# Sampled attention in diagonal 32-wide tiles, with the distances made by TensorE

### What does this kernel compute?

```python
off = off.reshape(Bq, Q, H, NK).transpose(0, 2, 1, 3)
...
loc_x = jnp.mod(ref + off + loc, sign_lens[:, None, None, None])
...
x0 = jnp.floor(ix)
dx = ix - x0
...
sk = 0.5 * (w0 * _gather_pad0(Kh, i0) + w1 * _gather_pad0(Kh, i1))
sv = 0.5 * (w0 * _gather_pad0(Vh, i0) + w1 * _gather_pad0(Vh, i1))
scores = jnp.einsum('bhqd,bhqkd->bhqk', Qh / math.sqrt(HD), sk)
attn = jax.nn.softmax(scores, axis=-1)
ctx = jnp.einsum('bhqk,bhqkd->bhqd', attn, sv)
```

### What does the change do?

The 16 heads become four groups of four. A partition is now a group, a query of 8 and a head of its group. Scores and values become four matmuls a block: rows and columns of one group of 32 partitions (scores), 32 columns of the 48-row window (values). The result has 4 head columns and not 16. TensorE forms the distances: positions are split into a high and a low part, transposed, and multiplied by a constant selector in fp32r, in four pieces of 480; ScalarE takes the absolute value from PSUM. The sample scores of a batch lie in PSUM. GpSimd sums six of the eight blocks, VectorE two. Positions are stored through 32 transfers and not two. The order on TensorE and ScalarE changes.

```diff
-BV = 5
+BV = 2
+HG = 4
+CG = H // HG
...
-            qblk = sn("qblk", [P, 2, 2 * QG, H])
+            qblk = sn("qblk", [P, T, HG])
+            turnx = sn("turnx", [P, 2, 4, P])
+            xrow = sn("xrow", [P, NBATCH, P], F32R)
+            picks = sn("picks", [P, KW], F32R)
...
+        PIECES = 4
+        PIECE = KW // PIECES
+        XT_BANK = [2, 3, 6, 2]
...
+        def scores5(g):
+
+            return ps[:, 7, g % 2 * 64:g % 2 * 64 + BB * NK]
...
-                sp.dma_start(xpos.rearrange("(i p) j -> p i j", p=P)[:, ts, :], xq[:, ts, :]).then_inc(s_xst, 16)
-                sp.wait_ge(s_xst, 16 * (h + 1))
+                for i in range(NTH * h, NTH * (h + 1)):
+                    for c in range(CG):
+                        sp.dma_start(xpos[i * NBLK // TT:(i + 1) * NBLK // TT, c].rearrange("n q r -> n (q r)"),
+                                     xq[:, i, c * HG * NK:(c + 1) * HG * NK]).then_inc(s_xst, 16)
+                sp.wait_ge(s_xst, 16 * NTH * CG * (h + 1))
...
+            for k in range(4):
+                some = xb[:, k * NBLK // 4:(k + 1) * NBLK // 4, :].rearrange("p (g b) k -> p g (b k)", b=BB)
+                high, low = turnx[:, k % 2, :, 0:BB * NK], turnx[:, k % 2, :, P // 2:P // 2 + BB * NK]
+                pool.wait_ge(s_xb[k], 16)
...
+                pool.tensor_copy(high.bitcast(F32R), some).then_inc(s_xh, 1)
+                pool.wait_ge(s_xh, k + 1)
+                pool.tensor_tensor(low, some, high, ALU.subtract).then_inc(s_split, 1)
...
                 for g in range(NBATCH):
-                    if g + 2 < NBATCH:
-                        pool.wait_ge(s_hw, g)
-                        distance(g + 2)
...
+            def distances(g):
+
+                if g >= 3:
+                    act.wait_ge(s_hw, g - 2)
+                for m in range(PIECES):
+                    act.wait_ge(s_dist, PIECES * g + m + 1)
+                    act.activation(hat[:, g % 3, m * PIECE:(m + 1) * PIECE], ps[:, 4 + m % 2, 0:PIECE], ACT.Abs).then_inc(s_abs, 1)
...
                         act.wait_ge(s_sub, g + 1)
-                        act.activation(sc5[:, g % 2, :], sc5[:, g % 2, :], ACT.Exp, scale=near_scale).then_inc(s_ex, 1)
+                        act.activation(scores5(g), scores5(g), ACT.Exp, scale=near_scale).then_inc(s_ex, 1)
                     if g + 2 < NBATCH:
-                        hats(g + 2)
+                        distances(g + 2)
...
-                    if g // 2 + 2 < NBATCH // 2:
-                        queries(g // 2 + 2, range(g % 2 * H // 2, (g % 2 + 1) * H // 2))
+                    if g + 2 < NBATCH:
+                        hats(g + 2)
...
-                        dve.tensor_tensor(own[:].rearrange("p (a b) q h -> p a (b q) h", a=2),
-                                          ps[:, bank:bank + 2, :].rearrange("p a (n h) -> p a n h", h=H),
-                                          la("half_rows").unsqueeze(1).unsqueeze(1).to_broadcast([P, 2, QG // 2, H]),
-                                          ALU.mult).then_inc(s_own, 1)
+                        dve.tensor_tensor(own[:], ps[:, 6, 0:QG * HG].rearrange("p (n h) -> p n h", h=HG),
+                                          la("half_rows").unsqueeze(1).to_broadcast([P, QG, HG]), ALU.mult).then_inc(s_own, 1)
...
-                    pe.wait_ge(s_sub, g - 1)
+                    pe.wait_ge(s_prod, g - 1)
                 for b in range(BB):
                     n = (g * BB + b) * QB
-                    at = g % 2 * QG + b * QB
-                    last = pe.matmul(ps[:, g % 2, b * WIN:(b + 1) * WIN], qblk[:, g // 2 % 2, at:at + QB, :].rearrange(
-                        "p q h -> p (q h)"), keyT[:, n:n + WIN], start=True, stop=True)
+                    for c in range(CG):
+                        cs = slice(c * P // CG, (c + 1) * P // CG)
+                        last = pe.matmul(ps[cs, g % 2, b * WIN:(b + 1) * WIN], qblk[cs, n:n + QB, :].rearrange("p q h -> p (q h)"),
+                                         keyT[cs, n:n + WIN], start=True, stop=True)
...
+            def distances(g):
...
+                for m in range(PIECES):
+                    if PIECES * g + m >= 2:
+                        pe.wait_ge(s_abs, PIECES * g + m - 1)
+                    pe.matmul(ps[:, 4 + m % 2, 0:PIECE], xrow[:, g, :], picks[:, m * PIECE:(m + 1) * PIECE], start=True,
+                              stop=True).then_inc(s_dist, 1)
...
-                    if g >= 2:
-                        pe.wait_ge(s_own, g - 1)
+                    if g >= 1:
+                        pe.wait_ge(s_own, g)
                     for b in range(BB):
-                        bank = 4 + 2 * (g % 2) + b // 4
-                        last = pe.matmul(ps[:, bank, (b % 4) * D:(b % 4 + 1) * D], vwin[:, g % 3, b, :],
-                                         attT[:, g % 2, b, :], start=True, stop=True)
+                        for c in range(CG):
+                            cs = slice(c * P // CG, (c + 1) * P // CG)
+                            last = pe.matmul(ps[cs, 6, b * P // CG:(b + 1) * P // CG], vwin[:, g % 3, b, cs],
+                                             attT[:, g % 2, b, cs], start=True, stop=True)
...
-                scores(2)
-                for g in range(NBATCH):
-                    turn_weights(g)
-                    if g + 3 < NBATCH:
-                        scores(g + 3)
-                    if g == NBATCH - 1:
+                pe.wait_ge(s_xts, 4)
+                for g in range(NBATCH + 2):
+                    if g + 2 < NBATCH:
+                        distances(g + 2)
+                        scores(g + 2)
+                    if g == NBATCH:
...
-                    values(g)
+                    if g >= 2:
+                        values(g - 2)
+                    if g < NBATCH:
+                        turn_weights(g)
```

More of the change, by code:

```diff
@@ L66 @@
                      ("br1", E), ("b1_0", E * FC), ("b1_1", E * FC), ("b2_1", E * FC), ("point", HK), ("head", HK),
-                     ("token", TT), ("b2_0", D), ("b3_1", D), ("base", TT), ("window", WIN), ("head_rows", H), ("half_rows", H)])
+                     ("token", TT), ("b2_0", D), ("b3_1", D), ("base", TT), ("head_rows", HG), ("half_rows", HG),
+                     ("pick", BB * NK), ("pick_window", WIN)])
 def xattn_ffn_kernel(nc, x_in, ctx_in, ctxT_in, mask_in, early_in, late_in, w1_0_in, w2_0_in, w1_1_in, w2_1_in, w3_1_in, out):
@@ L97, in xattn_ffn_kernel @@
         w2_0 = sb("w2_0", [P, E, FC, D])
-        mask = sb("mask", [4, S2 // 4], I32)
         xres = sb("xres", [P, TT, D])
@@ L148, in xattn_ffn_kernel @@
             rsum = sa("rsum", [P, TT])
+            mask = sa("mask", [4, S2 // 4], I32)
             psums, oT = xn[:].rearrange("p i d -> p (i d)"), lnT
@@ L193, in xattn_ffn_kernel @@
             vwin = sn("vwin", [WIN, 3, BB, D])
-            own = sn("own", [P, BB, QB, H])
+            own = sn("own", [P, QG, HG])
             pairs = sn("pairs", [P, BB - BV, 2, WIN])
@@ L209, in xattn_ffn_kernel @@
         vtab = nc.dram_tensor("window_values", (NV, D), F32).ap()
-        xpos = nc.dram_tensor("window_positions", (T, HK), F32).ap()
+        xpos = nc.dram_tensor("window_positions", (NBLK, CG, QB, HG * NK), F32).ap()
         in_early, in_late, in_x, in_mask = sem("in_early"), sem("in_late"), sem("in_x"), sem("in_mask")
@@ L264, in xattn_ffn_kernel @@
         s_ok, s_okn, s_flag, s_xst, s_xb = sem("ok"), sem("okn"), sem("flag"), sem("xst"), [sem(f"xb{k}") for k in range(4)]
-        s_dist, s_hat, s_qb, s_near, s_sub, s_ex, s_attn, s_hw, s_at, s_aT, s_aTs, s_av, s_own = (
-            sem(n) for n in ("dist", "hat", "qb", "near", "sub", "ex", "attn", "hw", "at", "aT", "aTs", "av", "own"))
+        s_dist, s_abs, s_hat, s_qb, s_near, s_sub, s_ex, s_attn, s_hw, s_at, s_aT, s_aTs, s_av, s_own = (
+            sem(n) for n in ("dist", "abs", "hat", "qb", "near", "sub", "ex", "attn", "hw", "at", "aT", "aTs", "av", "own"))
+        s_picks, s_split, s_xh, s_xt, s_xts = (sem(n) for n in ("picks", "split", "xh", "xt", "xts"))
         s_gt = sem("general_tile")
@@ L373, in _ @@
                 sp.wait_ge(s_near, 1)
-                sp.wait_ge(s_qb, 2 * H)
-                sp.wait_ge(s_hat, 4)
+                sp.wait_ge(s_qb, NH * HG)
+                sp.wait_ge(s_hat, 2)
                 for k in range(4):
@@ L475, in _ @@
             experts_lows(0)
[L476 to L487, removed]
+            pool.wait_ge(s_x, NH)
+            pool.memset(turnx[:, :, :, 0:P - 1], 0.0)
+            pool.memset(turnx[:, :, :, P - 1:P], 1.0).then_inc(s_split, 1)
+            pool.tensor_tensor(picks[:].rearrange("p (j w) -> p j w", w=WIN),
+                               la("pick").unsqueeze(2).to_broadcast([P, BB * NK, WIN]),
+                               la("pick_window").unsqueeze(1).to_broadcast([P, BB * NK, WIN]), ALU.add).then_inc(s_picks, 1)
+            pool.wait_ge(s_split, 1)
+            for k in range(4):
```

(132 more changed lines are left out.)

### Where does the old version spend its time?

The page is one execution under the profiler, slowest core; times in us unless marked ns, Lnnn a source line. Parts: engine busy times, 40 slices in busy tenths (PEclk is TensorE's granted clock), DMA queues, the critical chain, the costliest instruction groups (busy, mean ns, idle before and its releaser), DMA issues.

```text
span 772.3 us, 8624 instructions
## 1 busy us (share of the span) xinstructions
PE 654.3 (85%) x2736; PEld 514.4 (67%) x2736; DVE 667.2 (86%) x830; ACT 394.6 (51%) x648; POOL 504.1 (65%) x323
## 2 busy tenths in 40 slices
PE   5778999999996999999626878778776899999996
PEld 3446888788874777777425767667665667777774
DVE  5969999679998879999699999999997768888885
ACT  3424555666663656655366756656511544444441
POOL 0956778999995557775038877677651546666653
PEclk9869999999998699999855555555555699999999
DMA  9800000000005000006052000000000000000000
GB/s 324 245 29 0 1 1 0 1 1 1 0 1 203 16 1 1 0 1 204 15 34 31 20 22 10 22 20 11 21 11 4 0 1 0 1 0 1 1 1 28
DMA packets 33974, 24.86 MB, mean 32 GB/s; under 512 B 18068, under 2 KB 26432, under 8 KB 33412
## 3 DMA queue, kind: packets, MB, share of 16 engines
q1 hardware_dynamic: 33780, 23.53, 11.0%
q10 hardware_dynamic: 144, 0.72, 0.2%
HBM read 22.85 MB, written 1.40 MB: 31 GB/s over the span
## 4 chain that ended last, share of the span: by engine, by line
PE 46%; DVE 36%; issue 13%; ACT 2%; POOL 1%; DMA 1%; DVEq 0%; POOLq 0%
PE ps L1299 12%; PE ps L1301 11%; PE ps L1300 11%; DVE hh L967 6%; DVE sc L1093 4%; DVE att L1110 4%; DVE mx L804 3%; PE ps L1382 3%; DVE own L1085 2%; DVE ctxoT L1097 2%; DVE gated L931 2%; PE ps L1327 2%; DVE accT L940 1%; PE ps L1282 1%; DVE prodn L1075 1%
## 5 line engine op out<-in xcount | busy, mean ns | idle before, releaser
L434 POOL TENSOR_TENSOR hl<-hraw,hh 128x512 fp32r<-128x512 f32 x80 | 116.0, 1451 | 103.4 <-DVE hh L967 103.4
L472 POOL TENSOR_TENSOR pTl<-pT,pTh 128x512 fp32r<-128x512 f32 (+1 forms) x102 | 159.6, 1588 | 25.4 <-ACT pTh L597 16.1
L870 DVE TENSOR_TENSOR xn<-xn,pT 128x512 f32<-128x512 f32 x100 | 132.0, 1320 | 18.1 <-ACT pT L596 12.3
L596 ACT ACTIVATE pT<-ps 128x512 f32<-128x512 f32 (+1 forms) x102 | 61.0, 598 | 74.6 <-PE ps L1382 71.5
L967 DVE CAST hh<-hraw 128x512 fp32r<-128x512 f32 x128 | 91.2, 722 | 4.5 <-ACT hraw L654 4.4
L501 POOL TENSOR_TENSOR steps<-hat,sc 128x1920 f32<-128x1920 f32 x16 | 54.6, 3413 | 42.0 <-DVE sc L1117 41.7
L1299 PE MATMUL ps<-lnTl,wh 128*128 128x512 f32 x192 | 78.8, 410 | 3.2 <-DVE hraw L1266 2.2
L735 ACT ACTIVATE sg<-ps,late 128x512 f32<-128x512 f32 x64 | 43.9, 689 | 72.8 <-PE ps L1301 72.8
L408 POOL TENSOR_TENSOR wl<-w,wh 128x512 fp32r<-128x512 f32 x40 | 57.9, 1458 | 30.7 <-ACT wh L609 30.7
L1301 PE MATMUL ps<-lnTh,wh 128*128 128x512 f32 x192 | 77.4, 403 | 0.0
L1300 PE MATMUL ps<-lnTh,wl 128*128 128x512 f32 x192 | 77.4, 403 | 0.0
(11 more groups left out here) (198 smaller groups left out, 1552.0 us busy)
## 6 DMA issues: line engine op xcount, KB each, us to landing
w<-in_w SPq DMA_DIRECT2D x3, 2048.0 KB, 9.8
ctxT<-in_ctxT SPq DMA_DIRECT2D x3, 1024.0 KB, 9.9
vwin<-window_values SPq DMA_DIRECT2D x16, 192.0 KB, 3.0
late<-in_late SPq DMA_DIRECT2D x1, 1040.5 KB, 12.8
early<-in_early ACTq DMA_DIRECT2D x1, 705.5 KB, 6.1
xres<-in_x SPq DMA_DIRECT2D x1, 512.0 KB, 5.6
window_values<-vst SPq DMA_DIRECT2D x1, 512.0 KB
out_x<-xres SPq DMA_DIRECT2D x2, 256.0 KB, 2.4
```

Source lines behind the costliest of these rows:

```text
L434: pool.tensor_tensor(hl[:, n % 2, c, :], hraw[:, c, :], hh[:, n % 2, c, :].bitcast(F32), ALU.subtract).then_inc(s_hlp, 1)
L472: pool.tensor_tensor(pTl[0:n, j % NPB, :], pT[0:n, j % NPB, :], pTh[0:n, j % NPB, :].bitcast(F32), ALU.subtract).then_inc(s_pl, 1)
L596: act.activation(pT[0:n, j % NPB, :], ps[0:n, j % 3, :], ACT.Exp).then_inc(s_p, 1)
L870: dve.tensor_tensor(dst, dst, pT[0:n, j % NPB, :], ALU.add).then_inc(s_sum, 1)
```

### How fast was the old version?

| What | Value |
|---|---|
| Device time, median of 3 runs | 775.39 us (773.53 to 781.24) |
| Span of the profiled execution | 772.3 us |
| Busy over the span: PE, DVE, ACT, POOL | 85%, 86%, 51%, 65% |
| Start of L1103 in two successive batches | 447.14 and 458.80 us: one batch in 11.66 us |
| 460 to 480 us, busy: PE, DVE, ACT, POOL | 14.45, 19.83, 14.08, 13.99 us |
| 460 to 480 us, TensorE's granted clock | 0.50 of full speed |
| DVE product L1075, `sc` L1093, `own` L1085, each batch | 2.15, 2.15, 1.22 us |
| PE transposes L1585, 8 of a batch | 1.90 us |
| PE scores L1558, 16 records of a batch | 3.49 us |
| ACT absolute value L677, relu L679, copy L709 | 1.79, 1.90, 1.00 us |

### Faster or slower?

The edit cost 1.7% of the run time.

The changed kernel took 789.45 us (786.99 to 792.4, 4 runs) where the kernel before took 775.22 us (4 runs beside it): a ratio of 1.017, 95% interval 1.0136 to 1.0204, so slower by 1.4 to 2.0%. The profiled execution has a span of 785.1 us, against 772.3.

What follows compares the result with a forecast made beforehand. It took VectorE, hardly idle at 11.66 us a batch, as the bound, and afterwards an order tying the engines near 8. The 50 us gained, less some 4 for positions and some for TensorE, gave 733 us, 8 in 10 between 708 and 768.

Steps and rivals of the forecast that it cites:

- Positions stored in 32 transfers, split and turned, cost some 4: Before the loop: storing positions in 32 transfers, splitting and turning them was to add some 4 us.
- A period near 8: Sampled attention loop: two batches were to take 15.7 us, so one near 8 us where it took 11.66.
- the chain that had been forecast: Loop order: sums, transposes 1.9, distances 2.5, copy, relu 1.9, exponential, normalisation 0.6, GpSimd 6.8: 15.7 us for two batches.
- A gain of 50 us in the loop: Sampled attention loop: 3.7 us less a batch over 16 batches, the first few having taken 9 us, was to give 50.
- Durations of the single operations: Loop: `att` about 0.95 us, subtraction 0.3, `own` and `ctxoT` 0.4 each, GpSimd's sums near 1.4 + 0.8 + 0.8.
- The rival with the highest price, 32-wide tiles running one after another on TensorE (825 us): Loop: TensorE would need 15 us a batch, near 825 us in all; slower by over 1% was given 0.13.
- its many small instructions: TensorE's many small instructions were to cost some more us beside the 4 for positions.

### Why was the prediction wrong?

**The outcome and its main cause.** The kernel became 1.7% slower because the sampled stage starts 24.9 us later (first product at 430.1 and not 405.2 us), while the loop, which was to pay for that, gained only 10.2 us. The loop gained little because VectorE waits in each batch for value matmuls that stand behind other work on TensorE: `own`, which reads them, waited 46.7 us in 120 us of the loop. With these matmuls moved ahead of the distances and scores alone, the kernel took 756.68 us where the changed kernel took 789.45. That is the larger cause, 32.8 us. The late start comes first of all from the store of the positions in 32 transfers of 10 KB: with two stores of 160 KB in their place alone, the kernel took 772.2 us, 17 us less. With both edits it took 742.46 us. The two kernels with two stores leave out the regrouping of the positions by heads and so do not compute the same attention. They show the price of the 32 stores; a correct kernel that regroups in fewer transfers was not run.

**"Positions stored in 32 transfers, split and turned, cost some 4": wrong, mis-sized.** The start is 24.9 us later. Counting from the first step of the position arithmetic to the first product removes what lies upstream: 21.1 us before, 44.7 in the changed kernel, 28.8 with two stores. So of 23.5 us more, 15.9 are the stores, and 7.7 the splitting, transposes, distances and ScalarE's order. The forecast gave no working for its 4 us. What the small transfers cost is their issue: SyncE took 0.64 us from one to the next, 16 before the first loads (10.2 us) and 16 more before the last (13.4 us). In the kernel before, the two stores' records on SyncE were 0.37 and 0.94 us, and the first landed 2.1 us after its issue. The flag, which tells the engines to take the window path, is computed on TensorE behind the last transposes; moving only its matmuls ahead took off 3.5 us.

**"A period near 8": wrong, a ring was overlooked.** The mean from first product to last is 10.07 us, and 10.97 from the fifth on. The forecast followed one chain, through GpSimd's sums and ScalarE. It didn't ask where the values land in TensorE's new order. Batch g's values used to be issued right behind its transposes, in TensorE's turn g, and VectorE reads them in its turn g + 3. Now they come two turns later, behind the transposes of the turn before and this turn's distances and scores. VectorE still reads them in the middle of its turn g + 3, ahead of the sum `att` that feeds the next transposes. So the path closes: a ring that each batch goes through once. In a short batch the ring is transposes 1.90, distances with their waits for ScalarE 2.3, scores 0.8, values 0.7, then on VectorE `own` (each head's own rows of the values' result) 0.42, the window sum of the product 2.07, `ctxoT` and softmax start 0.57, `att` 0.96, with the hand-overs 9.8 us and no slack. That batch had TensorE's scores and values at a granted clock of 1.00 (2.4 GHz). At 0.50 (1.2 GHz) they take 1.4 and 1.05 us on this path, and the batch 10.8; five batches, in which TensorE also stood still in or before the value matmuls for 0.3 to 1.9 us, took 11.4 to 12.1. Taking distances and scores out of the ring gave 7.97 us; there the chain that had been forecast, with the values in it, is the bound, two batches in 16.44 us where 15.7 was forecast without them. That chain was the right second bound, and not the first.

**A gain of 50 us in the loop: too large even without the ring.** The loop gained 10.2 us. With the values moved ahead it takes 119.5 us from the first product to the last where the kernel before took 161.3, a gain of 41.8. The forecast took 3.7 us for each of 16 batches, less where the first few had taken 9. But there are 15 distances between products, and in the kernel before the first was 5.7 us and the last 9.4.

**Durations of the single operations: right.** `att` 0.95 us for 0.95, `own` and `ctxoT` 0.42 and 0.41 for 0.4, the subtraction 0.21 for 0.3, GpSimd's sums 1.41 + 0.79 + 0.79 for 1.4 + 0.8 + 0.8. In the kernel before the short subtraction had lasted up to 2.45 us: in each of the 13 batches in which it ran beside a GpSimd operation it ended with that operation, within 0.1 us, and in the three others it took 0.20. By the Trainium skill, "SBUF — State Buffer", section "Who interferes with whom", a VectorE instruction with two SBUF inputs contends with a GpSimd instruction that reads SBUF. The trace agrees: held up to 2.45 us with both inputs in SBUF, and 0.21 with one in PSUM, also where it ran within a GpSimd sum (439.44 to 440.84 us). These savings were real, yet VectorE spent them waiting: busy 13.1 us of 20, down from 19.8.

**The rival with the highest price, 32-wide tiles running one after another on TensorE (825 us): it did not happen.** Of a batch's scores, 64 records took 0.88 us at a granted clock of 1.00 and 1.50 at 0.50, where 16 full-width ones had taken 3.49 at 0.50; 64 records of the values took 0.76 and 1.08, where 16 had taken 3.78. One after another they were put at 5.1 and 3.4 us. By the Trainium skill, "TensorEngine Tiling (Array Packing)", section "Key Properties", different tiles can load weights and multiply in parallel; the trace agrees, with 1.50 us for 64 records that last 0.28 us each in the median. The kernel got slower for reasons that stood in the diff and that this rival did not name.

### What carries over to other kernels?

Price a transfer that is cut into small ones by the issuing queue's spacing (0.64 us here) times their number, from the first issue to the one that the next stage needs. When the order on an engine changes, follow each of its results to the consumer: work that had batches of slack can enter the ring of the loop although it is short. And when busy times fall and the period doesn't, look for the one operation whose idle time before it grew.

### What did the runs show that I had not expected?

- SyncE's stores of 10 KB were spaced 0.64 us apart, but for two that took 2.61 and 1.74 us. Those of 160 KB, with sixteen times the data, took 0.37 and 0.94 us on SyncE in the kernel before. With two stores in the changed kernel the landing of the first came 2.1 us after its issue.
- Splitting work into 32-wide tiles cost TensorE little in issue: 64 records, each with its weight load, took 0.76 us, 12 ns each, at a granted clock of 1.00, and 1.08 us, 17 ns each, at 0.50.
- TensorE's granted clock changed from batch to batch in the changed kernel: it was 1.00 in the scores and values of one (500 to 501 us) and 0.50 in those of the next (510 to 511 us). It was 0.50 throughout from 440 to 560 us in the kernel before, and from 440 to 540 us in the kernel with the values moved ahead.
- GpSimd's building of the selector, outside the loop, delayed a VectorE operation on a [128, 8] tile at 375.8 us: it took 2.87 us where it took 0.17 before, and ended with GpSimd's 3.45 us operation. Some 1.3 us of it reached the start of the position arithmetic.
- In the changed kernel TensorE stood still in or before the value matmuls of five batches, 5.5 us in all, for nothing the profile shows, the longest stop 1.93 us. The batches with such a stop are the longest, 11.4 to 12.1 us. Why TensorE stopped stays open, and so whether these stops belong to its many small instructions, for which the forecast had added a few us.
